# State-space loop of an eight-core four-stage block: one 640-column scan in place of two, another layout of the PSUM banks, another order in the set-up, and constants made on chip

## The chip, the cores and the metric

The kernel runs on all 8 cores of one Trainium2 chip. Each core runs the same program on its own piece of the data, and no core waits for another. The metric is device microseconds (us) of the slowest core; lower is better.

## The reference, cut to what matters

Four sequences of 1024 tokens by 128 channels pass through four blocks: a state-space layer (`_L0_attn`), a mixture of experts (`_L0_ffn`), a dynamic convolution (`_L1_attn`) and six layers of windowed attention with a feed-forward network (`_L1_ffn`). The change touches the first block alone, and the loading of constants ahead of it:

```python
x_dbl = einsum('bld,ed->ble', u, W_x)            # u: layer-normed input
dt_raw, B_sel, C_sel = x_dbl[..., :64], x_dbl[..., 64:80], x_dbl[..., 80:]
dt = softplus(einsum('blr,dr->bld', dt_raw, W_dt) + b_dt)
A = -exp(A_log)                                   # 128 channels x 16 states
A_bar = exp(dt[..., None] * A)
dB_u = (dt * u)[..., None] * B_sel[:, :, None, :]
h[l] = A_bar[l] * h[l-1] + dB_u[l]                # an associative scan over the 1024 tokens
y = einsum('bldn,bln->bld', h, C_sel)             # sum over the 16 states
return y + u * D_param
```

So there are 16 independent recurrences (states) per channel; each needs its decays `A_bar`, its inputs `dB_u`, a scan along time, a product with C, and a sum over the states.

## The kernel before, in words

**Tiling.** Channels lie on the 128 partitions, time along the columns. Each sequence is split over two cores. A core needs the outputs of its last 640 columns only (`MAIN`); the 384 columns ahead of them (`PRE`) serve to bring the state up to where its outputs begin. For those 384 columns no scan is run: the kernel needs only the one state value at their end. `dt_pre` is summed from one column to the next once in the set-up (the scan on line 348), so that exp(A x sum) in a column is the whole decay from that column to the end of the 384, and the state is a weighted sum: `before(n)` multiplies the decays by the inputs and adds them up in one VectorE instruction (line 361, tile `weighed`, with its sum in `h_pre`).

**Start.** SyncE issues the loads one by one (line 2147 and after): the first half of the input x (512 columns), `centre`, `mean`, `eps`, the second half of x, `hot`, then the weights of this stage. `eps` is a 128x4 table of constants. All engines wait for `norm_loaded` to reach 48 (three loads of 16) before they begin. Meanwhile TensorE runs 11 matmuls on a tile of zeros (`keep_busy`, line 107), which nothing reads. Then comes a layer norm of two chunks of 512 columns (`norm_pass`): TensorE centres a chunk (line 136), ScalarE squares it (152), TensorE averages (140), ScalarE takes a logarithm with `eps` as bias and an exponential (157, 159), VectorE multiplies (169, `u_norm`).

**Set-up of the state-space stage** (`ssm_stage`). For each of two chunks TensorE makes `raw` (line 231) and the B and C rows (line 235), in the order raw 0, B/C 0, raw 1, B/C 1. ScalarE copies them out in the same order (301, 303), behind a load of its softplus table (298). TensorE multiplies `raw` by `w_dt` (245), ScalarE applies the softplus (308, tiles `dt_pre` and `decay`), VectorE splits B and C into bf16 parts (342 to 345), sums `dt_pre` (348) and makes `dtu` = dt x u (352), GpSimd its first 384 columns (406). TensorE runs 9 more `keep_busy` matmuls (line 247) before the first product of the loop.

**The loop over 16 states.** It is written out engine by engine, and each engine runs its part in the order in which it is written. For state n:

- TensorE spreads row n of B over all partitions, `b_mm(n)`, into banks 4 and 5 (line 265), and the row of C, 320 columns each into banks 6 and 7 (line 284). `y_mm` (line 256) adds up the products with C through an identity matrix, 320 columns each in banks 2 and 3.
- ScalarE copies B out, `b_keep(n)` (line 319, 1024 columns, tile `b_rep`, double-buffered), and makes the decays by an exponential (line 328), 512 columns into bank 0 and 512 into bank 1. Bank 0 so holds the 384 columns ahead and the first 128 of the 640.
- GpSimd makes `dbu` = `dtu` x `b_rep` (line 413, 1024 columns, double-buffered). Of state 0 it makes 512 columns, and VectorE the other 512 (line 355).
- VectorE runs `before(n)` (361), then `by_c(n-1)`, the product of the state before with C (line 385, tile `hc`), then the scan of state n in two pieces: 128 columns from bank 0 (`scan(n, 0)`, line 377), 512 from bank 1 (`scan(n, 1)`, line 377), the second started from the last column of the first.

What one engine waits for: the exponentials of state n wait until the scan piece of state n-1 that reads their bank has ended; `dbu` of state n waits for the scan of state n-2 (its buffer); `c_mm(n)` waits for `by_c(n-1)`. After the last state VectorE adds `u x D` (line 396, `x_b`), and the next layer norm begins.

## Time and profile before

| what | us |
|---|---|
| median of 3 runs | 780.16 |
| lowest and highest of them | 780.01 and 876.04 |
| the profiled execution's own time | 779.73 |
| its span on the slowest core (core 0), first to last instruction | 778.0 |
| spans of the 8 cores | 776.7 to 778.0 |

The trace is that of core 0. The span begins with its first instruction; 1.73 us of the profiled execution's time lie outside it. The state-space stage with the norm ahead of it takes the first tenth of the span; the rest belongs to code that the change does not touch. All times of instructions below are us from the start of that span.

### The profile page before, as it was taken

The numbers are of one execution on the slowest core, as the hardware profiler recorded it, in microseconds if no ns is written. First come the engines' busy times: TensorE is split into PE (matmuls) and PEld (weight loads), VectorE is DVE, ScalarE is ACT, GpSimd is POOL, SyncE is SP. The second block draws the span as 40 slices with busy tenths as digits, with TensorE's granted clock in tenths as the row PEclk, the third lists the DMA queues.
The fourth block names the chain that finished last, engine by engine and source line by source line (L and its number), as shares of the span: only waits on it lengthen the run. The fifth ranks groups of instructions, "written<-read, shape, count | busy, mean of one in ns | idle before, by whom it ended". The sixth has DMA issues, their size and how long they took to land.

```text
span 778.0 us, 16700 instructions; the slowest of 8 cores (776.7 to 778.0 us)
## 1 busy us (share of the span) xinstructions
PE 729.7 (94%) x5948; PEld 532.5 (68%) x5948; DVE 588.3 (76%) x1059; ACT 620.4 (80%) x1191; POOL 445.3 (57%) x276
## 2 busy tenths in 40 slices
PE   8767999997977899999999999999999999999986
PEld 2334777885744577777777777777777777777864
DVE  3897332587858888888888888888888888888442
ACT  5775847785446889889988899899988998999863
POOL 2885021468859676666556686656565686655410
PEclk9999999999999999999999999999999999999999
DMA  7911100002530010012000310013000200000000
GB/s 187 317 58 54 56 0 2 1 1 94 185 109 1 2 55 2 1 56 90 2 1 2 89 58 1 3 55 91 1 1 2 84 1 2 1 2 1 2 2 18
DMA packets 13975, 32.87 MB, mean 42 GB/s; under 512 B 3340, under 2 KB 5932, under 8 KB 12356
## 3 DMA queue, kind: packets, MB, share of 16 engines
q1 hardware_dynamic: 13892, 31.79, 13.1%
q8 instruction: 49, 0.80, 0.4%
q14 instruction: 34, 0.28, 0.1%
HBM read 27.26 MB, written 4.52 MB: 41 GB/s over the span
## 4 chain that ended last, share of the span: by engine, by line
PE 72%; POOL 6%; issue 6%; DVE 3%; ACT 3%; POOLq 0%; DVEq 0%; ACTq 0%
PE banks L1897 13%; PE banks L1664 13%; PE banks L1809 7%; PE banks L1875 7%; PE banks L1759 6%; PE banks L1958 5%; PE banks L522 4%; PE banks L544 4%; PE banks L1860 3%; POOL tap_acc L865 3%; PE banks L1989 2%; POOL qk_rot L1724 1%; POOL qk_rot L1717 1%; PE banks L1740 1%; PE banks L1928 1%
## 5 line engine op out<-in xcount | busy, mean ns | idle before, releaser
L1844 POOL TENSOR_TENSOR prob<-prob,row_inv 128x1024 f32<-128x1024 f32 x30 | 57.1, 1903 | 159.2 <-DVE row_inv L1839 159.2
L1717 POOL TENSOR_TENSOR qk_rot<-qk_rot,rot_b 128x1024 f32<-128x1024 f32 x60 | 142.1, 2369 | 7.8 <-DVE rot_b L1711 7.8
L1724 POOL TENSOR_TENSOR qk_rot<-qk_rot,rnorm 128x1024 f32<-128x1024 f32 x60 | 114.3, 1906 | 27.5 <-ACT rnorm L1688 27.5
L1897 PEld LDWEIGHTS banks<-y_t,w_vo 128*128 128x128 f32 x960 | 118.0, 191 | 15.8 <-issue 13.3
L1897 PE MATMUL banks<-y_t,w_vo 128*128 128x128 f32 x960 | 127.8, 277 | 0.6 <-ACT y_t L1634 0.5
L1664 PE MATMUL banks<-w_qk,x_a 128*128 128x512 f32 x240 | 121.8, 609 | 3.8 <-DVE rot_b L1711 3.7
L1710 DVE TENSOR_TENSOR qk_rot<-banks,rot 128x512 f32<-128x512 f32 x120 | 82.8, 690 | 22.2 <-ACT qk_sq L1670 22.1
L1670 ACT ACTIVATE qk_sq<-banks 128x512 f32<-128x512 f32 x120 | 71.7, 597 | 24.0 <-PE banks L1664 22.7
L1711 DVE TENSOR_TENSOR rot_b<-banks,rot 128x512 f32<-128x512 f32 x120 | 81.6, 680 | 0.0
L1963 ACT ACT_TABLE_LOAD x60 | 77.0, 1283 | 1.1
L1759 PE MATMUL banks<-ident,qk_rot 128*128 128x128 f32 x480 | 73.2, 276 | 2.3 <-issue 1.0
L1677 DVE TENSOR_REDUCE norm_sq<-qk_sq 128x16 f32<-128x1024 f32 x60 | 72.8, 1213 | 0.8
L1634 ACT ACTIVATE q_z<-banks 64x512 f32<-64x512 f32 x120 | 70.5, 588 | 2.9 <-PE banks L1759 1.1
L1759 PEld LDWEIGHTS banks<-ident,qk_rot 128*128 128x128 f32 x480 | 54.5, 141 | 26.6 <-issue 24.1
L1809 PE MATMUL banks<-k_t,q_z 128*64 128x64 f32 x1920 | 69.6, 226 | 2.9 <-ACT banks L1799 2.9
L1809 PEld LDWEIGHTS banks<-k_t,q_z 128*64 128x64 f32 x1920 | 61.3, 138 | 12.5 <-ACT banks L1799 8.2
L1875 PE MATMUL banks<-prob_t,x_keys 64*128 64x512 f32 x240 | 67.7, 641 | 0.8 <-ACT prob_t L1634 0.6
L1958 PEld LDWEIGHTS banks<-xn,w 128*128 128x128 f32 x360 | 42.4, 179 | 25.6 <-issue 25.6
L1664 PEld LDWEIGHTS banks<-w_qk,x_a 128*128 128x128 f32 x240 | 38.9, 192 | 26.9 <-issue 16.6
L1958 PE MATMUL banks<-xn,w 128*128 128x128 f32 x360 | 53.0, 283 | 1.1 <-DVE xn L1945 0.8
L573 ACT ACTIVATE moe_hid<-banks,evec 128x256 f32<-128x256 f32 (+1 forms) x96 | 35.7, 436 | 22.9 <-PE banks L522 21.7
L1634 ACT ACTIVATE y_t<-banks 128x512 f32<-128x512 f32 x90 | 50.5, 595 | 2.8 <-PE banks L1875 1.8
(201 smaller groups left out, 1436.2 us busy)
## 6 DMA issues: line engine op xcount, KB each, us to landing
w_qk<-in_w_qk SPq DMA_DIRECT2D x6, 1024.0 KB, 6.5
vo_mem<-vo_out SPq DMA_DIRECT2D x8, 512.0 KB, 4.1
w_vo<-vo_mem SPq DMA_DIRECT2D x4, 1024.0 KB, 6.1
wv_t<-in_wv_t SPq DMA_DIRECT2D x12, 256.0 KB, 2.9
w_o<-in_w_o SPq DMA_DIRECT2D x12, 256.0 KB, 3.5
w_up<-in_w_up SPq DMA_DIRECT2D x1, 2048.0 KB
w_dn<-in_w_dn SPq DMA_DIRECT2D x1, 2048.0 KB
w<-in_w SPq DMA_DIRECT2D x6, 341.0 KB, 3.3
```

What stands on the lines that cost most here:

```text
L1634: return nc.scalar.activation(out, src, ACT.Copy)
L1664: nc.tensor.matmul(bank[j % 2][:, :], x_a[:, blk(n)], w_qk[:, layer % 2, j * BANK:(j + 1) * BANK], start=True, stop=True).then_inc(S["proj ...
L1710: nc.vector.tensor_tensor(by_half(qk_rot[:, u, part]), raw, table(0), ALU.mult)
L1711: nc.vector.tensor_tensor(by_half(rot_b[:, part]), raw[:, :, ::-1, :], table(2 * DH), ALU.mult).then_inc(S["crossed%d" % j], 1)
L1717: nc.gpsimd.tensor_tensor(both, both, rot_b[:, side * INNER:(side + 1) * INNER], ALU.add).then_inc(S["rope%d" % side], 1)
L1724: nc.gpsimd.tensor_tensor(heads, heads, rnorm[:, u, side * HEADS:(side + 1) * HEADS].unsqueeze(2).broadcast_to([P, HEADS, DH]), ALU.mult). ...
L1759: ins = nc.tensor.transpose(turn_bank(u, 1 + j)[:, m * P:(m + 1) * P], qk_rot[:, u, (4 * j + m) * P:(4 * j + m + 1) * P], ident[:, :])
L1809: ins = nc.tensor.matmul(scores[64 * hpl:64 * hpl + 64, (2 * hpp + w2) * 2 * WIN:(2 * hpp + w2 + 1) * 2 * WIN], q_z[:, u, hp, w, :, :].rea ...
L1875: ins = nc.tensor.matmul(out_bank(u, w2)[:, :], x_keys[64 * w2:64 * w2 + 64, g % 3, wb, :], prob_t[64 * w2:64 * w2 + 64, wb, :, :].rearran ...
L1897: ins = nc.tensor.matmul(out_bank(u, 6)[:, 0:BLK], w_vo[:, layer % 2, HP * r + hp, :], y_t[:, i, :], start=(i == 0), stop=(i == HEADS - 1))
L1958: ins = nc.tensor.matmul(ffn[0:m, j * BLK:(j + 1) * BLK], w1[:, s, col + r:col + r + m], xn[:, :], start=True, stop=True)
L1963: act.preload_act_table_set(name)
```

## The change

Six edits, in words, with the names used above:

1. The decays are made in two other pieces: 384 columns (those ahead) into bank 2 (`a_behind`), and 640 columns in one exponential that runs over banks 0 and 1 (`a_abar`).
2. One scan of 640 columns per state, reading both banks, replaces the two.
3. C's 640 columns lie in the last 128 columns of bank 2 and all of bank 3, next to the decays of the 384 columns. Since TensorE, ScalarE and VectorE then all use bank 2, two waits come in: ScalarE's 384-column exponential of state n waits for `before(n-1)` (`a_sum`) and for the first C product of state n-1 (`a_c_mm`), and the first C product of all waits for `before(0)`. The sum over states moves to banks 6 and 7, as 512 and 128 columns.
4. In the set-up TensorE makes B/C 0, B/C 1, raw 0, raw 1, and ScalarE copies in that order, with the load of its softplus table behind the first copy. `b_keep(0)` no longer waits for the scan of `dt_pre` and the negated `A`; the exponential behind it does.
5. Of state 0, VectorE makes 640 columns of `dbu` (before 512) and GpSimd 384 (before 512), and GpSimd no longer waits for VectorE's `dtu` for these.
6. `eps` is written by four memsets of one column each on VectorE, not loaded, and TensorE runs 7 `keep_busy` matmuls ahead of the first norm, not 11.

Cut to its core:

```diff
-        raw_mm(0)
         bc_mm(0)
+        bc_mm(1)
+        raw_mm(0)
         raw_mm(1)
-        bc_mm(1)
...
-            for half in range(2):
-                ins = nc.tensor.matmul(bank[2 + half][:, 0:HALF], k.ident[:, :],
-                                       hc[:, n % 2, half * HALF:(half + 1) * HALF], start=(n == 0),
-                                       stop=(n == N_ST - 1))
+            for to, at in ((bank[6], slice(0, most)), (bank[7][:, 0:few], slice(most, MAIN))):
+                ins = nc.tensor.matmul(to, k.ident[:, :], hc[:, n % 2, at], start=(n == 0), stop=(n == N_ST - 1))
...
+            if n == 0:
+                pe.wait_ge(S["a_sum"], 1)
             need(pe, S["a_hc"], n)
...
+            for to, at in ((bank[2][:, BANK - few:BANK], slice(PRE, PRE + few)), (bank[3], slice(PRE + few, SLEN))):
+                nc.tensor.matmul(to, pick[:, N_ST + n, :], bc3[:, at], start=True, stop=True).then_inc(S["a_c_mm"], 1)
...
-            for c in range(NCH):
-
-                need(act, S["a_scan"], NCH * (n - 1) + c + 1)
-                nc.scalar.activation(bank[c][:, :], decay[:, c * BANK:(c + 1) * BANK], ACT.Exp,
-                                     scale=a_neg[:, n:n + 1]).then_inc(S["a_abar"], 1)
+            need(act, S["a_sum"], n)
+            need(act, S["a_c_mm"], 2 * n - 1)
+            nc.scalar.activation(bank[2][:, 0:PRE], decay[:, 0:PRE], ACT.Exp, scale=a_neg[:, n:n + 1]).then_inc(S["a_behind"], 1)
+            need(act, S["a_scan"], n)
+            nc.scalar.activation(k.banks[:, 0:MAIN], decay[:, PRE:SLEN], ACT.Exp, scale=a_neg[:, n:n + 1]).then_inc(S["a_abar"], 1)
...
+        def scan(n):
+
+            dve.wait_ge(S["a_abar"], n + 1)
+            dve.wait_ge(S["a_sum"], n + 1)
+            if n == 0:
                 dve.wait_ge(S["a_dtu"], 2)
+            need(dve, S["a_hc"], n - 1)
+            nc.vector.tensor_tensor_scan(h[:, n % 2, :], k.banks[:, 0:MAIN], dbu[:, n % 2, PRE:SLEN], h_pre[:, n % 2:n % 2 + 1],
+                                         ALU.mult, ALU.add).then_inc(S["a_scan"], 1)
...
-            keep_busy(nc, pe, k.idle, k.bank[7], 11)
+            keep_busy(nc, pe, k.idle, k.bank[7], 7)
...
+            for column, value in enumerate((EPS, 2.0, -TINY, TINY)):
+                nc.vector.memset(k.eps[:, column:column + 1], value).then_inc(G["zeros_made"], 1)
```

VectorE in a repeat of the loop, before: two rows of `h` (line 377) stand behind each `hc`.

```order
L361 SCALAR_TENSOR_TENSOR weighed,h_pre<-banks,dbu 128x384 [waits a_dbu,a_abar]
L385 TENSOR_TENSOR hc<-h,banks 128x640 [waits a_c_mm,a_scan]
L377 SCALAR_TENSOR_TENSOR h<-banks,h_pre,dbu 128x128 [waits a_hc,a_sum,a_abar]
L377 SCALAR_TENSOR_TENSOR h<-banks,h,dbu 128x512 [waits a_scan,a_dtu,a_abar]
L361 SCALAR_TENSOR_TENSOR weighed,h_pre<-banks,dbu 128x384 [waits a_dbu,a_abar]
```

And VectorE in the same place of the changed program (lines are those of the changed file):

```order
L360 SCALAR_TENSOR_TENSOR weighed,h_pre<-banks,dbu 128x384 [waits a_dbu,a_behind]
L378 TENSOR_TENSOR hc<-h,banks 128x640 [waits a_c_mm,a_y_mm,a_scan]
L371 SCALAR_TENSOR_TENSOR h<-banks,h_pre,dbu 128x640 [waits a_hc,a_sum,a_abar]
```

The scan of 128 and that of 512 columns have become one of 640; the wait of the second for the first (`a_scan`) is gone, and `weighed` waits for the exponential of its own bank.

ScalarE from the end of the first norm to the second repeat, before (`bc` is the copy of B and C, `b_rep` that of one spread row of B, `banks<-decay` the exponentials):

```order
L297 ACTIVATE a_neg<-avec 128x16 [waits ssm_loaded]
L298 ACT_TABLE_LOAD
L301 ACTIVATE raw<-banks 64x512 [waits a_raw_mm]
L303 ACTIVATE bc<-banks 96x512 [waits a_bc_mm]
L301 ACTIVATE raw<-banks 64x512 [waits a_raw_mm]
L303 ACTIVATE bc<-banks 96x512 [waits a_bc_mm]
...
L319 ACTIVATE b_rep<-banks 128x1024 [waits a_ready,a_b_mm,a_gap,a_dt]
L328 ACTIVATE banks<-decay,a_neg 128x512 x2
L319 ACTIVATE b_rep<-banks 128x1024 [waits a_b_mm]
L319 ACTIVATE b_rep<-banks 128x1024 [waits a_dbu,a_dtu,a_b_mm]
L328 ACTIVATE banks<-decay,a_neg 128x512 [waits a_scan] x2
```

The same stretch of the changed program:

```order
L294 ACTIVATE a_neg<-avec 128x16 [waits ssm_loaded]
L297 ACTIVATE bc<-banks 96x512 [waits a_bc_mm]
L300 ACT_TABLE_LOAD
L297 ACTIVATE bc<-banks 96x512 [waits a_bc_mm]
L303 ACTIVATE raw<-banks 64x512 [waits a_raw_mm] x2
...
L316 ACTIVATE b_rep<-banks 128x1024 [waits a_b_mm,a_dt]
L326 ACTIVATE banks<-decay,a_neg 128x384 [waits a_exp,a_gap]
L328 ACTIVATE banks<-decay,a_neg 128x640
L316 ACTIVATE b_rep<-banks 128x1024 [waits a_b_mm]
L316 ACTIVATE b_rep<-banks 128x1024 [waits a_dbu,a_dtu,a_b_mm]
L326 ACTIVATE banks<-decay,a_neg 128x384 [waits a_c_mm,a_sum]
L328 ACTIVATE banks<-decay,a_neg 128x640 [waits a_scan]
```

Both copies of `bc` stand ahead of those of `raw`, and the table load between the two; in the loop, the two exponentials of 512 columns have become one of 384, with waits for C's product and for `before`, and one of 640, with the wait for the scan.

## Rows read from the trace of the kernel before

**Rows 1.** The chain that ended last, at the loop's end: start, us, what.
```profile
71.34 0.83 DVE hc L385
72.17 0.04 issue
72.21 1.34 PE banks L256 x4
```

**Rows 2.** One repeat in order of time: start, us, engine, line, what [idle before <-releaser].
```profile
38.22 0.53 DVE L361 SCALAR_TENSOR_TENSOR weighed<-banks,dbu 128x384 f32<-128x384 f32 x1
38.34 0.69 ACT L328 ACTIVATE banks<-decay,a_neg 128x512 f32<-128x512 f32 x1 [0.73 <-DVE h L377]
38.45 2.35 POOL L413 TENSOR_TENSOR dbu<-dtu,b_rep 128x1024 f32<-128x1024 f32 x1 [0.64 <-DVE h L377]
...
38.67 0.82 DVE L385 TENSOR_TENSOR hc<-h,banks 128x640 f32<-128x640 f32 x1
...
39.41 0.48 DVE L377 TENSOR_TENSOR_SCAN h<-banks,h_pre,dbu 128x128 f32<-128x128 f32 x1
...
39.55 0.45 PE L284 MATMUL banks<-bc,pick 96*128 96x320 bf16 x2 [1.04 <-DVE hc L385]
...
39.83 1.24 PE L256 MATMUL banks<-hc,ident 128*128 128x320 f32 x4
...
40.02 1.28 DVE L377 TENSOR_TENSOR_SCAN h<-banks,h,dbu 128x512 f32<-128x512 f32 x1
...
41.22 0.53 DVE L361 SCALAR_TENSOR_TENSOR weighed<-banks,dbu 128x384 f32<-128x384 f32 x1
```

**Rows 3.** Groups by line, 26 to 70 us: count | busy us, mean ns | idle before.
```profile
L413 POOL TENSOR_TENSOR dbu<-dtu,b_rep 128x1024 f32<-128x1024 f32 x15 | 35.3, 2354 | 8.9 <-DVE h L377 8.7
L328 ACT ACTIVATE banks<-decay,a_neg 128x512 f32<-128x512 f32 x29 | 20.1, 692 | 11.4 <-DVE h L377 11.4
L377 DVE TENSOR_TENSOR_SCAN h<-banks,h,dbu 128x512 f32<-128x512 f32 x15 | 19.3, 1284 | 2.0
...
L319 ACT ACTIVATE b_rep<-banks 128x1024 f32<-128x1024 f32 x13 | 13.1, 1004 | 0.0
```

**Rows 4.** From the set-up into state 1, in order of time.
```profile
17.84 2.12 PE L107 MATMUL banks<-idle 128*128 128x512 bf16 x9
...
20.21 1.55 DVE L352 TENSOR_TENSOR dtu<-decay,u_norm 128x640 f32<-128x640 f32 x1
...
20.51 1.02 ACT L319 ACTIVATE b_rep<-banks 128x1024 f32<-128x1024 f32 x1 [0.57 <-PE banks L265]
...
21.90 4.19 POOL L413 TENSOR_TENSOR dbu<-dtu,b_rep 128x512 f32<-128x512 f32 x2 [0.81 <-DVE dtu L352]
...
22.65 1.01 ACT L319 ACTIVATE b_rep<-banks 128x1024 f32<-128x1024 f32 x1
...
26.21 0.54 DVE L361 SCALAR_TENSOR_TENSOR weighed<-banks,dbu 128x384 f32<-128x384 f32 x1
```

**Rows 5.** The start of the program, in order of time.
```profile
1.31 4.87 PE L107 MATMUL banks<-idle 128*128 128x512 bf16 x11 [1.31 <-POOL idle L2194]
...
1.66 0.42 SPq L2147 DMA_DIRECT2D mean<-in_mean  x1
...
2.60 0.43 SPq L2147 DMA_DIRECT2D u_full<-in_x  x1
...
5.67 0.65 PEld L136 LDWEIGHTS banks<-u_full,centre 128*128 128x128 f32 x2 [0.39 <-DMA eps<-in_eps]
...
5.98 2.51 PE L136 MATMUL banks<-u_full,centre 128*128 128x512 f32 x4
...
8.40 1.98 PE L140 MATMUL banks<-nsq,mean 128*128 128x512 f32 x4
```

**Rows 6.** DMA issues of 2 to 6 us: count, KB each, median us to landing.
```profile
u_full<-in_x SPq DMA_DIRECT2D x1, 256.0 KB, 3.8
mean<-in_mean SPq DMA_DIRECT2D x1, 64.0 KB, 2.3
```

More of the change, by code:

```diff
@@ L269, in tensor @@
         b_mm(0)
-        keep_busy(nc, pe, k.idle, bank[2], 5)
+        keep_busy(nc, pe, k.idle, bank[6], 5)
         b_mm(1)
-        keep_busy(nc, pe, k.idle, bank[2], 4)
+        keep_busy(nc, pe, k.idle, bank[6], 4)
         for n in range(N_ST):
@@ L276, in tensor @@
             if n == 1:
-                keep_busy(nc, pe, k.idle, bank[2], 7)
+                keep_busy(nc, pe, k.idle, bank[6], 7)
             if n == N_ST - 2:
@@ L280, in tensor @@
                 keep_busy(nc, pe, k.idle, bank[4], 4)
+            if n == 0:
+                pe.wait_ge(S["a_sum"], 1)
             need(pe, S["a_hc"], n)
-            for half in range(2):
-                at = PRE + half * HALF
-                ins = nc.tensor.matmul(bank[6 + half][:, 0:HALF], pick[:, N_ST + n, :], bc3[:, at:at + HALF],
-                                       start=True, stop=True)
-            ins.then_inc(S["a_c_mm"], 1)
+            for to, at in ((bank[2][:, BANK - few:BANK], slice(PRE, PRE + few)), (bank[3], slice(PRE + few, SLEN))):
+                nc.tensor.matmul(to, pick[:, N_ST + n, :], bc3[:, at], start=True, stop=True).then_inc(S["a_c_mm"], 1)
             if n >= 1:
@@ L297, in scalar @@
         nc.scalar.activation(a_neg[:, :], avec[:, 0:N_ST], ACT.Exp).then_inc(S["a_exp"], 1)
-        act.preload_act_table_set("softplus")
+        for c in range(NCH):
+            act.wait_ge(S["a_bc_mm"], c + 1)
+            nc.scalar.activation(bc3[:, c * BANK:(c + 1) * BANK], bank[6 + c][0:96, :],
+                                 ACT.Copy).then_inc(S["a_hi"], 1)
+            if c == 0:
+                act.preload_act_table_set("softplus")
         for c in range(NCH):
@@ L350, in vector @@
         dve.wait_ge(S["a_dt"], 3)
[L351 removed]
+        main = slice(PRE, SLEN)
         nc.vector.tensor_tensor(dtu[:, main], decay[:, main], u_all[:, main], ALU.mult).then_inc(S["a_dtu"], 1)
@@ L354, in vector @@
         dve.wait_ge(S["a_b"], 1)
-        nc.vector.tensor_tensor(dbu[:, 0, second], dtu[:, second], b_rep[:, 0, second], ALU.mult).then_inc(S["a_dtu"], 1)
+        nc.vector.tensor_tensor(dbu[:, 0, main], dtu[:, main], b_rep[:, 0, main], ALU.mult).then_inc(S["a_dtu"], 1)
         def before(n):
-            dve.wait_ge(S["a_abar"], NCH * n + 1)
+            dve.wait_ge(S["a_behind"], n + 1)
             dve.wait_ge(S["a_dbu"], n + 1)
-            nc.vector.scalar_tensor_tensor(out=weighed[:, :], in0=bank[0][:, 0:PRE], scalar=1.0, in1=dbu[:, n % 2, 0:PRE],
+            nc.vector.scalar_tensor_tensor(out=weighed[:, :], in0=bank[2][:, 0:PRE], scalar=1.0, in1=dbu[:, n % 2, 0:PRE],
```

68 lines of the change are left out of this document (25 added, 43 removed).

## The prediction

> **What bounds the kernel now.** I read the chain of waits first, to see where the touched part ends: it leaves the loop through VectorE's last product with C at 71.34 and TensorE's sum over states at 72.21 [rows 1]. What follows is untouched code that waits for this sum, so a microsecond won ahead of 72.21 should be a microsecond at the end; nothing behind 66 us on core 0 waits for a load. Next I read one repeat of the loop in order of time [rows 2]. The reader is to see that VectorE is never idle in it: `before` starts at 38.22, the product with C at 38.67, the short scan at 39.41, the long one at 40.02, `before` again at 41.22. The repeat is 3.00 us = 0.45 + 0.74 + 0.61 + 1.20, all of it VectorE. Each step is a little shorter than its duration, since the next instruction starts before the last columns are out, except the 0.61: the short scan lasts 0.48, and the long one starts 0.13 after its end, since it waits for the last column. ScalarE and GpSimd have slack: before each first exponential 0.73, before each `dbu` 0.64 [rows 2]. Last I read the groups of the loop [rows 3] for durations, and the start and set-up [rows 4 to 6].
>
> **The scan (edits 1, 2).** The long scan costs 1.284 for 512 columns [rows 3], the short 0.48 for 128 [rows 2], so a column costs (1.284 - 0.48)/384 = 0.0021 and one scan of 640 columns 1.284 + 128 x 0.0021 = 1.55. Started to the next start it is 1.20 + 0.27 = 1.47, against 0.61 + 1.20 = 1.81. VectorE's repeat becomes 0.45 + 0.74 + 1.47 = 2.66. Bounds: no dearer than the two durations one after the other, 0.48 + 1.28 = 1.76 (a repeat of 2.87), and I see no way below 1.53. I take 1.55, since two points on a line are near to it.
>
> **What is late next in the loop.** I follow each engine from the end of the scan of state n-1, called 0; `before(n)` starts at -0.08.
>
> GpSimd: `dbu` starts 0.15 after the scan's end (40.02 + 1.28 = 41.30; in the repeat shown 38.45 for a scan that ended at 38.30) and lasts 2.35 [rows 2, 3]. VectorE takes it up 0.12 later: the two first ones end at 21.90 + 4.19 = 26.09 and `before(1)` starts at 26.21 [rows 4]. From that start to the end of the next scan it is 0.45 + 0.74 + 1.55 = 2.74. This circle goes through two states, because `dbu` has two buffers: (0.15 + 2.35 + 0.12 + 2.74)/2 = 2.68. It is just longer than VectorE's own 2.66, so I take 2.68 for a repeat. In the kernel before the same circle is 5.70 long against 6.00, so it does not show.
>
> ScalarE: 512 columns of exponential cost 0.692 and 1024 of copy 1.004 [rows 3]; the slope of both is about 0.0008 a column, which gives 0.59 for 384 and 0.80 for 640 columns. The 640 start at 0.04 (38.34 after 38.30) and end at 0.84; the scan that needs them starts at 1.11, so they are hidden with 0.27 to spare. This is the cover that is thinner than before: then only the second bank waited for the whole scan. Behind them come `b_keep`, to 1.8, and the 384 columns, to 2.4; `before` needs those at 2.60. The new wait for C's product costs nothing if this order holds: `by_c(n-1)` ends near 1.2, TensorE's C product starts 0.06 after it and its first half is out 0.3 later, near 1.55, before ScalarE comes to it at 1.8. What queues behind that wait is the 640-column exponential, and the scan waits for it.
>
> TensorE: C's products 0.45 and the sum over states 1.24 [rows 2], B's products some 0.6, together 2.3 of 2.68. The sum over states ends 0.25 before `by_c` needs it. As 512 and 128 columns it has the same columns, but passes of 128 are shorter than the load of the next weights; I allow 0.1, which shows only once, behind the last state (bounds 0 and 0.25).
>
> **The sum for the loop.** `before(1)` starts at 26.21 now. The repeats from there to `before(15)` are 14; they now take 3.00 and will take 2.68: -0.32 x 14 = -4.45. From `before(15)` to the last product with C it is 71.34 less 68.22 (26.21 + 14 x 3.00 = 68.21) = 3.12, and will be 2.78: -0.34. Together -4.8.
>
> **Where the loop starts (edits 3 to 5).** B/C first lets VectorE's splitting of B and C begin earlier, by the place of one copy in ScalarE's row at least. But what releases the first B product is TensorE's own row of 9 fill matmuls, 17.84 to 19.96 [rows 4], and these start behind the `w_dt` products, which are no earlier: TensorE still has the same four products ahead of them, and ScalarE copies `raw` last, now behind both copies of B and C. So the first copy of B stays at 20.51, within 0.05. Behind it ScalarE runs exponentials of 384 and 640 columns in place of twice 512, the same columns, and the second copy of B stays at 22.65 [rows 4]. GpSimd's `dbu` of state 1 needs that copy, takes 2.35, and so `before(1)` stays at 26.21 + 0.05, although `before(0)` comes some 0.4 earlier. That is why the set-up's new order earns nothing: the cover is the fill, then `b_keep(1)`. Bounds: -0.4 (that of `before(0)`) and +0.5 (a copy that waits for the table load of 1.28 more than I reckon).
>
> Here a rule bears on edit 5. The row: VectorE's 640-column `dtu`, both inputs in SBUF, took 1.55 beside GpSimd [rows 4], where the product with C of as many columns, one input in a PSUM bank, takes 0.82, and GpSimd's `dbu` in the loop stays at 2.35 however VectorE runs beside it [rows 2, 3]. The Trainium skill, page "SBUF — State Buffer", section "Who interferes with whom", says that a VectorE instruction with two SBUF inputs contends with GpSimd for a shared read interface, and that one with at most one SBUF input does not. By that rule, the loop's denser VectorE does not slow `dbu` (my 2.68 holds), and in state 0 one of the two parts of `dbu` waits for the other, some 0.8: the copy of B is out at 21.53, VectorE's part ends 0.82 later at 22.35, GpSimd's at 23.2 or so, and the copy that its `dbu` of state 1 waits for is out at 22.65 + 1.01 = 23.66 [rows 4]; by the opposite reading (sharing without regard to inputs), `dbu` in the loop would grow, which is the second rival below.
>
> **The start (edit 6).** The first centring matmul starts at 5.98, when the 11 fill matmuls are through (1.31 + 11 x 0.427 = 6.0); its weights had waited for `eps` until 5.67 [rows 5]. With 7 the fill ends at 1.31 + 2.99 = 4.30; `mean` lands at 1.66 + 2.3 = 3.96 [rows 5, 6], the four memsets are done by 1.3. So chunk 0 starts 1.68 earlier. Chunk 1 of x lands at 2.60 + 3.8 = 6.4 now and is issued 0.47 earlier, so near 5.9. TensorE is at its lower level here: 0.427 for 512 bf16 columns is 1.2 GHz, and chunk 0 takes 0.85 a pass; later fill takes (2.12 - 0.2)/9 = 0.21, which is 2.4 GHz [rows 4, 5]. On core 0 the level rose within chunk 0's second pass, near 7.3, after 6 us of work without a gap. If it rises then again, chunk 0 runs from 4.30 to 6.0, chunk 1 from 6.0 to 7.5, and the averaging starts at 7.55 in place of 8.40 [rows 5]. That is -0.85; chunk 1 may land up to 0.3 later, and I take -0.8 (bounds: 0, if chunk 1 or the level eats it all, and -1.1).
>
> **The sum.** -0.8 (start) + 0.05 (set-up) - 4.8 (loop) + 0.1 (last sum over states) = -5.45. Against the profiled execution's own 779.73 this is 774.3. The two close runs before, 780.01 and 780.16, lie 0.3 to 0.4 above it, so I predict a median of 774.7, 0.7% less. About 2% is what a measurement of this kernel can tell from no change, so this counts as no change.
>
> **Rivals.** (a) The start gives nothing: chunk 1 lands no earlier, or the level rises later by as much as chunk 0 gained. For it: the loads share the engines. Against: `eps` held three things. It gives 774.7 + 0.8 = 775.5.
>
> (b) GpSimd becomes the bound in earnest, by contention or a later hand-over. For it: its circle has only 0.02 more than VectorE's. Against: its durations are the same all through the loop [rows 3]. With 0.2 more for each `dbu` a repeat is 2.78 and the time 774.7 + 15 x 0.1 = 776.2.
>
> (c) The long scan costs as much as the two, or ScalarE's 640 columns come late because the wait for C's product holds them. A repeat of 2.87 gives 774.7 + 15 x 0.19 = 777.5. For it: the 0.27 and 0.2 to spare. Against: each step of that order has its row.
>
> (d) Slower: TensorE's clock. With 4 of 11 fill matmuls gone, the level does not rise before the loop on the slowest core. Its place is from chunk 1 of the norm to the first B product: some 2 + 2 + 8 + 2 f32 passes on the path at 0.43 more each and 9 fills at 0.21 more make 14 x 0.43 + 9 x 0.21 = 7.9, which gives 782.6. It decides from about 13 slow passes on. Against: TensorE keeps working, on x itself, from 4.30, and the level had risen by the time the averaging ran: its four f32 passes took 1.98, or 0.44 each [rows 5], where chunk 0's took 0.85.
> The Trainium skill, page "TensorE: Matmul & The Clock Gate", section "What's actually happening", says that the lower clock is the default and that activity lifts it; by that rule less fill can only delay the rise. The trace agrees as far as it goes: the level rose only after work.
>
> **Chances.** Forecast, with its own spread of 774.0 to 775.3: 0.58. (a) 0.16, (b) 0.12, (c) 0.10, (d) 0.04. The range that leaves out under 2 in 10 reaches from 773.2 (the set-up's -0.4 and the start's -1.1, with some noise) to 777.2, most of the way to (c). All cases lie within 2% of 780.16 (764.6 to 795.8), so: faster by over 2% 0.01, within 2% 0.97, slower 0.02.
>
> **What would show it.** In the changed profile: one scan a state of 1.55; 14 repeats of 2.66 to 2.70 on VectorE; `dbu` of 2.35 with some 0.33 idle ahead of each; `before(1)` about 25.4, and from there the last product with C some 40.3 later (14 x 2.68 + 2.78); the first averaging matmul near 7.6. The prediction is wrong if the repeat is above 2.75 or below 2.6, if VectorE waits for `banks` in the loop, if `before(1)` moves by more than the start does, or if the time saved at the loop's end is not there at the end of the program.

## The result, and the profile after

| | kernel before | changed kernel |
|---|---|---|
| median, us (11 runs each) | 779.95 | 777.68 |
| lowest, us | 779.60 | 776.83 |
| the profiled execution | 779.73 | 776.84 |
| its span on the slowest core | 778.0 (core 0) | 775.1 (core 2) |

The ratio is 0.9968, with a 95% interval of 0.9959 to 0.9977; ratios leave out executions in which the cores of a die ran long at a lower clock, such as one of 876.04 us of the kernel before. It is no change by 2%, but the gain is 2.3 us where 5.45 were forecast, and 777.68 lies above the range of 773.2 to 777.2.

The spans of the eight cores of the changed kernel, with the clock that TensorE was granted:

```profile
core 0: 772.3 us, clock 0.997
core 1: 774.1 us, clock 0.993
core 2: 775.1 us, clock 0.995
core 3: 772.5 us, clock 0.995
core 4: 773.7 us, clock 0.992
core 5: 774.0 us, clock 0.995
core 6: 772.8 us, clock 0.995
core 7: 771.4 us, clock 0.999
```

The cores spread over 3.7 us; before, they spread over 1.3 (776.7 to 778.0). Core 0, whose rows the prediction used, went from 778.0 to 772.3, 5.7 us less. The metric takes the slowest core, and this is another one now.

**The loop on core 0**, groups by line between 26 and 66 us (count | busy us, mean ns | idle before):

```profile
L405 POOL TENSOR_TENSOR dbu<-dtu,b_rep 128x1024 f32<-128x1024 f32 x14 | 33.0, 2359 | 4.6 <-DVE h L371 4.6
L371 DVE TENSOR_TENSOR_SCAN h<-banks,h_pre,dbu 128x640 f32<-128x640 f32 x15 | 23.1, 1543 | 0.0
...
L328 ACT ACTIVATE banks<-decay,a_neg 128x640 f32<-128x640 f32 x14 | 11.2, 798 | 6.5 <-DVE h L371 6.5
L360 DVE SCALAR_TENSOR_TENSOR weighed<-banks,dbu 128x384 f32<-128x384 f32 x15 | 8.2, 546 | 0.6 <-POOL dbu L405 0.6
L326 ACT ACTIVATE banks<-decay,a_neg 128x384 f32<-128x384 f32 x14 | 8.1, 578 | 1.2 <-PE banks L283 1.1
```

Against [rows 3]: one scan of 1.543 for those of 0.48 and 1.284; `dbu` still 2.36, with 4.6/14 = 0.33 idle ahead of each, where it had 0.6. VectorE's 0.6 of waiting for GpSimd is one wait, ahead of `before(1)`; behind it VectorE is never idle. Two repeats in order of time, on the same core:

```profile
46.95 0.56 DVE L360 SCALAR_TENSOR_TENSOR weighed<-banks,dbu 128x384 f32<-128x384 f32 x1
...
47.14 2.36 POOL L405 TENSOR_TENSOR dbu<-dtu,b_rep 128x1024 f32<-128x1024 f32 x1 [0.29 <-DVE h L371]
...
47.44 0.82 DVE L378 TENSOR_TENSOR hc<-h,banks 128x640 f32<-128x640 f32 x1
...
48.17 1.54 DVE L371 TENSOR_TENSOR_SCAN h<-banks,h_pre,dbu 128x640 f32<-128x640 f32 x1
...
49.63 0.53 DVE L360 SCALAR_TENSOR_TENSOR weighed<-banks,dbu 128x384 f32<-128x384 f32 x1
...
49.85 2.36 POOL L405 TENSOR_TENSOR dbu<-dtu,b_rep 128x1024 f32<-128x1024 f32 x1 [0.36 <-DVE h L371]
```

From `weighed` to `weighed` it is 2.68 us, for the 3.00 of [rows 2]. GpSimd's two idle times, 0.29 and 0.36, alternate, and from one `dbu` to the next it is 2.66 and 2.71 in turn: this is the circle through two states that the prediction described.

**The start and the loop's beginning on core 2**, the slowest, in order of time:

```profile
5.11 3.78 PE L136 MATMUL banks<-u_full,centre 128*128 128x512 f32 x4 [0.63 <-DMA mean<-in_mean]
...
8.69 2.62 PE L140 MATMUL banks<-nsq,mean 128*128 128x512 f32 x4
...
11.98 0.69 DVE L169 TENSOR_TENSOR u_norm<-banks,nrstd 128x512 f32<-128x512 f32 x1 [10.93 <-ACT nrstd L159]
...
27.11 2.62 PE L107 MATMUL banks<-idle 128*128 128x512 bf16 x6
...
27.68 0.82 DVE L378 TENSOR_TENSOR hc<-h,banks 128x640 f32<-128x640 f32 x1
...
29.52 0.74 PE L283 MATMUL banks<-bc,pick 96*128 96x128 bf16 x2
...
29.93 0.58 ACT L326 ACTIVATE banks<-decay,a_neg 128x384 f32<-128x384 f32 x1 [1.41 <-PE banks L283]
```

And the first two of these rows on core 0:

```profile
4.93 2.77 PE L136 MATMUL banks<-u_full,centre 128*128 128x512 f32 x4 [0.44 <-DMA mean<-in_mean]
...
7.61 1.98 PE L140 MATMUL banks<-nsq,mean 128*128 128x512 f32 x4
```

Two things are to be seen. First, the centring starts at 4.93 and 5.11 and not at 4.30, and what it waited for is `mean`. Second, on core 2 four centring passes take 3.78, against 2.51 in [rows 5] and 2.77 on core 0: TensorE stays at 1.2 GHz through both chunks, the averaging starts at 8.69 against core 0's 7.61, and `u_norm` comes at 11.98. Later on the same core six fill matmuls inside the loop take 2.62, or 0.43 each, which is 1.2 GHz again. C's product could start when `hc` is out, at 28.50, but stands behind these fill matmuls until 29.52, and ScalarE's 384 columns wait 1.41 for it. The windows of core 2 against those of core 7, the fastest (us of the window, busy time of each engine, then the granted clock in the column PEclk):

```profile
24.00:27.00 3.00, 1.49 (x7) 0.62 (x8) 2.11 (x3) 2.30 (x4) 2.57 (x2) 1.00 0.90 267
27.00:31.00 4.00, 3.94 (x11) 1.83 (x10) 3.21 (x5) 2.59 (x4) 3.31 (x3) 0.57 0.98 324
```

```profile
24.00:27.00 3.00, 2.40 (x12) 1.07 (x13) 2.44 (x5) 2.67 (x4) 3.00 (x2) 1.00 0.93 279
27.00:31.00 4.00, 3.31 (x15) 1.63 (x13) 4.00 (x6) 3.00 (x5) 3.02 (x3) 1.00 0.98 333
```

Core 2's clock is 0.57 between 27 and 31 us. From `before(1)` to the last product with C it needs 41.40, as do cores 4 and 6; the other five need 40.36.

**Where the time went.** I measured four stretches on each core: up to the first `u_norm`; from there to `before(1)`; the loop up to its last product with C; and the rest, from `x_b` on (the 2.26 us between the last two are equal in both kernels). The kernel before has three profiled executions (the one shown, e1 and e16), the changed one also (the one shown, e10 and e17). The means:

| us | start | set-up | loop | rest | span |
|---|---|---|---|---|---|
| before, 24 cores | 10.53 | 15.17 | 45.24 | 704.30 | 777.50 |
| changed, 24 cores | 10.46 | 15.22 | 40.80 | 704.61 | 773.35 |
| before, the slowest core of each | 10.94 | 15.17 | 45.29 | 704.32 | 777.97 |
| changed, the slowest core of each | 11.96 | 15.22 | 41.40 | 704.12 | 774.97 |

The mean core gains 4.15 us and the slowest 3.0. The loop gives 4.4 and 3.9 of it; the start gives 0.1 on the mean core and costs 1.0 on the slowest. (Where no clock falls, the loop's stretch goes from 45.12 to 40.36, or -4.76.) The three profiled executions of the changed kernel (776.84, 776.92, 776.48) are also among its quickest, so the last 0.7 us between them and the median lie in executions without a trace.

### The profile page after: what moved, and what is told of

It reads as the page before. It is cut to its first block, busy times and chain, and to the rows that moved or that the text cites. A ratio compares the mean times of both kernels' runs of the same rounds, so it can differ in the third digit from the quotient of the medians.

```text
span 775.1 us, 16674 instructions; the slowest of 8 cores (771.4 to 775.1 us)
## 1 busy us (share of the span) xinstructions
PE 729.8 (94%) x5939; PEld 531.2 (69%) x5944; DVE 585.6 (76%) x1047; ACT 620.0 (80%) x1191; POOL 445.3 (57%) x276
## 3 DMA queue, kind: packets, MB, share of 16 engines
HBM read 27.26 MB, written 4.52 MB: 41 GB/s over the span
## 4 chain that ended last, share of the span: by engine, by line
PE 73%; POOL 6%; issue 6%; DVE 3%; ACT 3%; POOLq 0%; DVEq 0%; ACTq 0%
PE banks L1889 13%; PE banks L1656 13%; PE banks L1801 8%; PE banks L1867 7%; PE banks L1751 6%; PE banks L1950 5%; PE banks L514 4%; PE banks L536 4%; PE banks L1852 3%; POOL tap_acc L857 3%; PE banks L1981 2%; POOL qk_rot L1716 1%; POOL qk_rot L1709 1%; PE banks L1732 1%; PE banks L1912 1%
```

## The experiments

Ratios are to the kernel before on the same chip. Its medians were 780.53 (e1 to e4), 783.82 (e5 to e8), 781.5 (e9 to e12) and 780.32 (e13 to e15); beside e16 and e17 it ran once, in 781.70. e5, e9, e16 and e17 are one execution each, so that the argument rests on their traces.

### Which half of the change costs: e1, e2, e3

e1 is the kernel before once more. e2 is the changed loop with the old start and the old order of the set-up:

```diff
-        bc_mm(0)
-        bc_mm(1)
-        raw_mm(0)
-        raw_mm(1)
+        raw_mm(0)
+        bc_mm(0)
+        raw_mm(1)
+        bc_mm(1)
...
-            load([(k.centre[:, :], dram["centre"]), (k.mean[:, :], dram["mean"])], "norm_loaded")
+            load([(k.centre[:, :], dram["centre"]), (k.mean[:, :], dram["mean"]), (k.eps[:, :], dram["eps"])], "norm_loaded")
...
-            keep_busy(nc, pe, k.idle, k.bank[7], 7)
+            keep_busy(nc, pe, k.idle, k.bank[7], 11)
```

e3 is the kernel before with edit 6 alone, the last two pieces the other way round, and the four memsets.

> The kernel before, once more, for the spans and granted clocks of its 8 cores in many executions. Theory A (the change makes the start depend on when TensorE's clock rises, and the slowest of 8 cores takes the latest): the 8 spans of one execution lie within 2 us of each other in most executions, as in the profiled one (776.7 to 778.0). Theory B (the spread of the cores is as large before as after, and the loop's gain is lost elsewhere): spans spread by 3 to 5 us, and a slowest core 1.5 or more above the median core.

> The loop's edits alone (banks, one scan, dbu of state 0), with the start (eps loaded, 11 fill matmuls) and the set-up's order of the kernel before. Theory A: the loop gives its 4.8 less 0.1 whatever the start, so the time is 780.0 - 4.7 = 775.3, below the changed kernel's 777.7, with spans of the cores as close as before. Theory B (the loop is worth only some 2.5 us at the end of the program): 777.5 to 778.

> The start's edit alone (eps by memset, 7 fill matmuls) in the kernel before. Theory A: on the slowest core it costs, since the clock rises late on some core: 780.5 to 782.5, with single cores 1 to 2 us above the others. Theory B: a gain of 0.4 to 0.8, so 779.2 to 779.6.

e1: 780.36, ratio 0.9997 [0.9988, 1.0006]. e2: 776.76, 0.9949 [0.9936, 0.9961]. e3: 781.66, 1.0011 [1.0002, 1.0021]. So with the start edit alone the kernel is slower by about a microsecond, and the loop without it is worth 3.8. In e3 the first `u_norm` is at 11.86 or later on four cores, and on core 6 at 13.75; in e1 it is at 10.91 or earlier on all eight. Core 6 of e3, in order of time:

```profile
1.31 3.17 PE L107 MATMUL banks<-idle 128*128 128x512 bf16 x7 [1.31 <-POOL idle L2196]
...
6.74 3.78 PE L136 MATMUL banks<-u_full,centre 128*128 128x512 f32 x4 [2.25 <-DMA mean<-in_mean]
...
10.31 2.96 PE L140 MATMUL banks<-nsq,mean 128*128 128x512 f32 x4
```

TensorE does nothing for 2.25 us, and its passes are at 1.2 GHz until past 12. e2 lies between the times of the two theories.

Not all of e3's microsecond is the start's. On each of its eight cores the loop takes 0.41 more than in the kernel before (45.53 for 45.12 where no clock falls), though no instruction of the loop was edited, and it is one step of one repeat: the gap between the two scans of state 3 is 0.54, where it is 0.13 in the others (states are counted from 0). Core 3 of e3:

```profile
32.42 0.48 DVE L377 TENSOR_TENSOR_SCAN h<-banks,h_pre,dbu 128x128 f32<-128x128 f32 x1
33.44 1.28 DVE L377 TENSOR_TENSOR_SCAN h<-banks,h,dbu 128x512 f32<-128x512 f32 x1 [0.54 <-DVE h L377]
```

e9, below, has the same gap in the same repeat on all its cores; the changed kernel has none. What makes it is not known, as no run tests it. The starts of the eight cores, which the traces show by themselves, carry the argument.

### What the loop's gain is made of: e5, e9

e5 is the changed kernel with the scan in two pieces again, of the same columns as before (`a_scan` then counts twice a state, and the waits on it are doubled). e9 adds ahead of the second piece two waits that the kernel before has there, which are both long met. The edit shown is e9's; e5 lacks the waits for `a_dtu` and `a_abar`:

```diff
-            nc.vector.tensor_tensor_scan(h[:, n % 2, :], k.banks[:, 0:MAIN], dbu[:, n % 2, PRE:SLEN], h_pre[:, n % 2:n % 2 + 1],
+            nc.vector.tensor_tensor_scan(h[:, n % 2, 0:BLK], k.banks[:, 0:BLK], dbu[:, n % 2, PRE:BANK], h_pre[:, n % 2:n % 2 + 1],
                                          ALU.mult, ALU.add).then_inc(S["a_scan"], 1)
+            dve.wait_ge(S["a_dtu"], 2)
+            dve.wait_ge(S["a_abar"], n + 1)
+            dve.wait_ge(S["a_scan"], 2 * n + 1)
+            nc.vector.tensor_tensor_scan(h[:, n % 2, BLK:MAIN], k.banks[:, BLK:MAIN], dbu[:, n % 2, BANK:SLEN],
+                                         h[:, n % 2, BLK - 1:BLK], ALU.mult, ALU.add).then_inc(S["a_scan"], 1)
```

> The changed kernel with its scan cut again in two, 128 and 512 columns, in the new layout of the banks, and all else as changed. Theory (the loop gained by the second scan's fixed cost and its wait): VectorE's repeat goes from 2.68 back to 3.00, and the stretch from before(1) to the last product with C from 40.36 to 45.1 us. Rival (the banks' layout or the single exponential gave part of it): a repeat of 2.75 to 2.95.

> The run with the scan in two pieces, and two more waits ahead of the second piece, for semaphores long reached (a_dtu, a_abar), as the kernel before has them there. Theory (of the 0.32 that a repeat lost, 0.1 was the time that VectorE spends on waits for long reached semaphores ahead of the second scan): the gap between the two scans goes from 0.03 to 0.13 again and the repeat from 2.90 to 3.00. Rival (the 0.1 came from the layout of the banks or the single exponential): the gap stays at 0.03 and the repeat at 2.90.

VectorE in a repeat of e5 (core 3):

```profile
37.84 0.82 DVE L381 TENSOR_TENSOR hc<-h,banks 128x640 f32<-128x640 f32 x1
38.57 0.48 DVE L371 TENSOR_TENSOR_SCAN h<-banks,h_pre,dbu 128x128 f32<-128x128 f32 x1
39.09 1.28 DVE L374 TENSOR_TENSOR_SCAN h<-banks,h,dbu 128x512 f32<-128x512 f32 x1
40.28 0.53 DVE L360 SCALAR_TENSOR_TENSOR weighed<-banks,dbu 128x384 f32<-128x384 f32 x1
```

And of e9:

```profile
38.75 0.82 DVE L383 TENSOR_TENSOR hc<-h,banks 128x640 f32<-128x640 f32 x1
39.48 0.48 DVE L371 TENSOR_TENSOR_SCAN h<-banks,h_pre,dbu 128x128 f32<-128x128 f32 x1
40.09 1.28 DVE L376 TENSOR_TENSOR_SCAN h<-banks,h,dbu 128x512 f32<-128x512 f32 x1
41.29 0.53 DVE L360 SCALAR_TENSOR_TENSOR weighed<-banks,dbu 128x384 f32<-128x384 f32 x1
```

Start to start the short scan takes 0.52 in e5 and 0.61 in e9, which is the value of before [rows 2]; a repeat is 2.90 and 3.00. The theory had e5 back at 3.00; it was the rival's range, 2.75 to 2.95, that e5 met, and e9 says what the rest was. So of the 0.32 us that a repeat lost, 0.22 are the merging of the scans and 0.10 are two waits that had been met long ago, some 0.05 each. The wait of one piece for the other's last column, to which the prediction gave 0.13, costs 0.04. e5 ran in 782.92 beside 783.82, e9 in 781.88 beside 781.5.

### More fill: e4, e6, e7, e8

All four are the changed kernel. The first edit shown is e4's; e8 has all of them. e4 has 11 fill matmuls at the start for 7, e6 has 9. e7 has 11 and six more where the loop begins; e8 adds three to the four ahead of the router of the second block.

```diff
-            keep_busy(nc, pe, k.idle, k.bank[7], 7)
+            keep_busy(nc, pe, k.idle, k.bank[7], 11)
...
-        keep_busy(nc, pe, k.idle, bank[6], 4)
+        keep_busy(nc, pe, k.idle, bank[6], 7)
...
+            if n == 0:
+                keep_busy(nc, pe, k.idle, bank[6], 3)
...
-        keep_busy(nc, pe, k.mask[:, 0, :], bank[3], 4)
+        keep_busy(nc, pe, k.mask[:, 0, :], bank[3], 7)
```

> The changed kernel with 11 fill matmuls ahead of the first norm in place of 7, and nothing else. Theory A: TensorE works without a gap until the norm, the clock has risen by the end of the second chunk on all cores, and the time is 775.0 to 775.8 although the norm starts at 6.0 again. Theory B (the fill is not what matters): the norm starts up to 1 us later and the time is 777.7 to 778.5.

> The changed kernel with 9 fill matmuls ahead of the first norm (7 in it, 11 in the run before). Theory A (it is the gap between the fill and the data that lets the clock rise late): with 9, to about 5.2 us, there is no gap on most cores, the norm starts up to 0.8 earlier than with 11, and the time is 776.2 to 776.8. Theory B (it is the number of fills that counts): between 776.6 and 777.7, so near 777.2.

> The changed kernel with 11 fills ahead of the norm, and with 3 more fill matmuls behind the second product of B and 3 behind the first of C, where TensorE stood idle 0.66 and 0.84 us. Theory A (the clock falls in the first states on one to three cores of eight, and costs each 1.05 us): no core shows a stretch from before(1) to the last product with C over 40.5, and the share of executions and cores at a mean clock of 0.993 or less goes down. The time is 776.0 to 776.6, not lower, since a fall behind the loop sets the slowest core. Theory B: no core's stretch changes, 776.6 or more.

> As the run before, and with 7 fill matmuls in place of 4 ahead of the router's product, where in two earlier runs (loop alone, 11 fills) five cores of 16 fell to the lower clock at 80 to 84 us and came out 2 us later. Theory A: these falls go away for 0.6 us on every core, the slowest core gains 0.5 to 1.5, and the time is 775.2 to 776.2. Theory B (the clock falls there for another reason than idle time just ahead): the falls stay, and the time is 776.8 to 777.4.

e4: 776.63, 0.9948 [0.9935, 0.9960], which neither theory had (775.0 to 775.8, or 777.7 and above). e6: 779.45, 0.9937 [0.9924, 0.9949]. e7: 779.37, 0.9939 [0.9923, 0.9954]. e8: 778.96, 0.9938 [0.9925, 0.995]. On the chip of e6 to e8, cores 0 to 3 ran at a lower clock in one or both of two dense stretches of the untouched code in every kernel traced there; core 3 of e8 shows it so (columns as above):

```profile
90.00:108.00 18.00, 18.00 (x70) 12.31 (x69) 5.05 (x13) 7.38 (x19) 2.90 (x4) 0.84 0.00 0
...
146.00:164.00 18.00, 18.00 (x129) 15.91 (x128) 8.51 (x19) 13.19 (x31) 7.88 (x10) 0.85 0.00 1
```

Those four cores set the time there, so the three ratios agree whatever the start did, and can't tell the fills apart. What can is the traces: the loop takes 40.33 to 40.38 on all eight cores of e4, e7 and e8, and 41.38 on one of e6. The three route fills bring nothing outside the interval.

### The same on an even chip: e10, e11, e12, e15

e10 is the changed kernel again, e11 and e15 are e7's kernel, and e12 is e6's with the loop's six fills.

> The changed kernel once more, on the same chip as the next two, so that these can be compared with it. Theory A: as in its first runs, cores with the clock late at the start or falling between 24 and 28 us, and a slowest core some 2.4 above the median core; 0.4% below the kernel before at most.

> The changed kernel with 11 fills ahead of the norm and 6 more in the first states, again. Theory A (start and first states are where the slowest core loses its gain): 1.0 to 1.8 us below the run before on this chip, its clock never low between 9 and 30 us on any core, and every core's stretch from before(1) to the last product with C at 40.4. Theory B (the clock's falls only move to later places): within 0.5 us of the run before.

> As the run before with 9 fills ahead of the norm. Theory A: the norm starts up to 0.8 earlier on cores whose data is there, and nothing is lost, so 0 to 0.6 below the run with 11. Theory B (with 9 some core rises late again): 0.3 to 1.5 above it.

> The same kernel as e11, unchanged, as the measure for e14 on the same chip: ratio to the kernel before 0.992 to 0.995. Both theories say the same of it.

e10: 778.23, 0.9960 [0.9947, 0.9973]. e11: 776.17, 0.9935 [0.9923, 0.9948]. e12: 776.89, 0.9942 [0.9929, 0.9955]. e15, on another chip: 776.77, 0.9958 [0.9945, 0.9971], a little less gain than expected. More fill gives back 2.1 us from e10 to e11, a little more than expected; on the chip of e15 it is 0.7 (to e13, the changed kernel with one load moved), which the intervals don't separate. With 9 at the start, two cores of e12 raise the clock late (`u_norm` at 12.7), and its time is 0.7 above e11's. e11's kernel was 0.4 to 0.65% below the kernel before in its three measurements; those of e4, e6, e8 and e12 are not told from it.

It still falls short of what the loop gained, for a third reason. Core 6 of e15, its slowest at 775.4, and core 7 at 771.7, in the second block's router and first expert:

```profile
80.00:84.00 4.00, 4.00 (x15) 3.25 (x15) 0.00 (x0) 1.35 (x3) 0.00 (x0) 0.58 0.10 36
```

```profile
80.00:84.00 4.00, 3.93 (x22) 3.14 (x22) 0.39 (x2) 2.61 (x7) 0.00 (x0) 1.00 0.12 44
```

Core 6 gets 15 matmuls done there for 22. Its rest of the program takes 707.1, core 7's 703.3. In the kernel before, the rest is 703.9 to 704.6 on all of 24 cores (the one shown, e1, e16), none of which has a fall in this place (nor has any core of e3); with the new loop it is 703.2 to 707.1 (chips other than that of e6 to e8). Of the changed kernel's three profiled executions e17 has such a fall on three cores; e11 and e15 have it on three and two, e2 and e4 on two and three. And core 4 of e9, whose loop takes 45.55 as the old one does, has it in the same code, which runs there at 85 to 89 us (clock 0.57, a rest of 706.8): so the short loop is not needed for it. Alone it costs some 1.5: core 3 of e15, with it and one later fall, has a rest of 705.8, core 0, with the later one only, 704.3.

### What made the start slow: e13, e14, e16, e17

The runs of the changed kernel showed `mean` landing 2.3 to 4.3 us after its issue, where the kernel before shows 2.0 to 2.6. e13 and e14 test whether the second half of x, now issued right behind it, is to blame: they put the small load of `hot` in the place that `eps` had, e13 in the changed kernel, e14 in that of e15.

```diff
+            load([(k.hot[:, :].bitcast(U16), dram["hot"])], "hot_loaded")
             load([(k.u_full[:, second], dram["x"][:, second])], "input_loaded1")
-            load([(k.hot[:, :].bitcast(U16), dram["hot"])], "hot_loaded")
```

> The changed kernel with one edit: the 6 KB load of `hot` is issued ahead of the second half of x, in the place that the load of `eps` had. Theory S (spacing): `mean` landed late because the 256 KB of x's second half are issued right behind it; with a small load between, `mean` lands 2.0 to 2.6 us after its issue on all eight cores, as in the 16 core traces of the kernel before, the first norm matmul starts at or before 4.6 on every core, and the slowest of u_norm(0) over the cores is no later than 10.9; the time is 0.4 to 1.5 us below that of the changed kernel (its 23 to 24 hundredths per cent ratio near 0.9965 becomes 0.994 to 0.9955). Theory F (few fills): what costs the microsecond is the fills that are gone, and `mean` lands late for another reason or lands early without help to the clock; then some cores still raise the clock only behind 8.5 us, u_norm(0) on the slowest core is at 11.3 or later, and the time is within 0.4 of the changed kernel's.

> The version with 11 matmuls of fill at the start and six more in the loop's beginning, with `hot` issued ahead of the second half of x. Theory S: `mean` lands 2.0 to 2.6 us after its issue, well ahead of the end of the fill at 6.0, so that the first norm matmul starts at 6.0 or before on all cores (in e11 it was 6.76 and 6.99 on two), u_norm(0) is at 11.05 or earlier on all of them, and the slowest core is 0.2 to 0.6 shorter than in e15. Theory F: no difference from e15 within 0.2.

e13: 777.43, 0.9966 [0.9954, 0.9979]. e14: 776.93, 0.9955 [0.9942, 0.9968], which is e15 within its interval. The theory of the spacing is refuted. In e13 `mean` still lands 3.4 to 4.0 after its issue on every core, `u_norm` is later than 11.9 on seven of eight, and the time is the changed kernel's.

So the row of before was read again. In it the 64 KB of `mean` land after 2.3 and the 2 KB of `eps` behind it after 3.5 us (core 0):

```profile
eps<-in_eps SPq DMA_DIRECT2D x1, 2.0 KB, 3.5
```

The three loads add to one semaphore, each in parts, 16 in all. e16 and e17 give each a semaphore of its own (two that are used for nothing else at that time), in the kernel before and in the changed one:

```diff
-            load([(k.centre[:, :], dram["centre"]), (k.mean[:, :], dram["mean"]), (k.eps[:, :], dram["eps"])], "norm_loaded")
+            load([(k.centre[:, :], dram["centre"])], "norm_loaded")
+            load([(k.mean[:, :], dram["mean"])], "stored")
+            load([(k.eps[:, :], dram["eps"])], "conv_loaded")
```

> The kernel before, in which `centre`, `mean` and `eps` each count on a semaphore of their own (they shared one); the loads and their order are as they were. Theory C (count): a load adds to its semaphore in 16 parts, and where three loads share one, the profile's landing of the first two is the moment at which 16 and 32 are reached, to which parts of later loads contribute; only the last one's landing (3.0 to 4.1 for the 2 KB of `eps`) is a true one. Then `mean`, alone on its semaphore, is shown to land 3.0 to 4.0 us after its issue on most of the eight cores, though nothing else has changed. Theory L (load): `mean` really lands 2.0 to 2.6 after its issue in this order of loads, and shows that here too. The time is that of the kernel before within 1 us by both.

> The changed kernel, in which `centre` and `mean` each count on a semaphore of their own. Theory C: `centre`, which showed 2.3 to 2.9 where it shared its semaphore, is shown at 2.7 to 3.8, and `mean` stays at 2.8 to 4.3 or so, as it was the last on the shared one already. Theory L: `centre` stays at 2.2 to 2.9. The time is that of the changed kernel within 1.5 us by both.

In e16, loads and their order as before, `mean` is shown at 3.4 to 3.7 on all eight cores. Core 0:

```profile
centre<-in_centre SPq DMA_DIRECT2D x1, 64.0 KB, 2.4
mean<-in_mean SPq DMA_DIRECT2D x1, 64.0 KB, 3.5
...
eps<-in_eps SPq DMA_DIRECT2D x1, 2.0 KB, 3.2
```

So the 2.3 of [rows 6] is hardly when `mean` landed. By theory C it is the moment at which the shared semaphore reached 32, with parts of `eps` among them. The other runs bear it out: where `mean` is alone on its semaphore or the last on it (16 executions, 128 cores), it is shown at 2.28 to 5.30, 3.4 in the median, and on a single core below 2.7; where `eps` follows on the same semaphore (before, e1, e2), at 2.0 to 3.0. `centre` moves less than expected: 2.3 to 3.0 in e16, and 2.4 to 3.3 in e17, where on four cores it stays below the 2.7 that I had named. The times are 779.79 and 776.48, as their kernels'.

Late rise of the clock, counted over the profiled cores (all four centring passes at 1.2 GHz, which puts the first `u_norm` at 11.36 or later): with the old start 0 of 32 (before, e1, e2, e16); with 7 fills and no load of `eps` 22 of 56 (the changed kernel, e3, e5, e9, e10, e13, e17), and core 7 of e3 has it fall at 8 us, behind 1.28 idle; with 9 fills 2 of 16 (e6, e12); with 11 fills 1 of 48 (core 0 of e4; the others are of e7, e8, e11, e14, e15). Three more cores with 11 fills have a late `u_norm` (11.30 to 11.54) at full clock: there `mean` landed 5.1 to 5.3 after its issue, and the centring began at 6.75 to 6.99. Over all these cores the first `u_norm` comes at 10.56 in the mean with the old start, at 10.92 with 7 fills and at 10.52 with 11; the slowest core of an execution has it at 10.97, 12.45 and 11.29. So the fills that were taken away are what costs, and dropping the load of `eps` earns nothing that these runs show.

## Why the prediction was wrong, point by point

- **The loop: right in kind and size.** A scan of 1.543 (said: 1.55), a repeat of 2.69 (2.68) and 40.36 from `before(1)` to the last product with C (40.3) on every core whose clock stood. ScalarE's 640 columns take 0.80 as reckoned, `dbu` stays at 2.36, so rivals (b) and (c) are out. The Trainium skill, page "SBUF — State Buffer", section "Who interferes with whom", says that a VectorE instruction with at most one SBUF input does not contend with GpSimd; the trace agrees, with `dbu` at 2.36 beside the denser VectorE. In state 0, where VectorE's part of `dbu` has two SBUF inputs, GpSimd's 384 columns beside it took 1.64 (core 0), against 2.36 for 1024 in the loop. The reason given for part of the gain was wrong: the gap of 0.13 between the scans was mostly the two met waits (e5, e9). The 0.1 for the last sum over states did not show: from the last product with C to `x_b` it is 2.26 in both kernels.
- **The set-up: right.** From the first `u_norm` to `before(1)` 15.22, for 15.16: +0.06 where +0.05 was said. `before(0)` comes 0.23 earlier relative to `u_norm` (12.45 for 12.68, forecast some 0.4), and it earns nothing, for the reason given.
- **The start: the step that failed, -0.8 predicted, +1.0 on the slowest core** (the mean core: -0.1). "`mean` lands at 1.66 + 2.3 = 3.96" rested on a row of a shared semaphore; in the median of the 128 cores it lands 3.4 after its issue, near 5.1. So the centring started near the 4.30 of the prediction on one core of eight (4.28, core 6, where `mean` did land after 2.28), and on the others at 4.52 to 5.20, behind a gap on TensorE. Next, "if it rises then again" took the level's rise near 7.3 for granted, "after 6 us of work without a gap", yet the prediction took four fills away and the late `mean` opened a gap. With 7 fills the rise comes late on 22 of 56 cores, with 11 on 1 of 48 though `mean` is as late there. On core 0 the term came out all the same, by luck: centring began 0.63 later than forecast, but the level rose near 6.6 (an estimate from its passes) and not 7.3, so that the averaging started at 7.61 (said: 7.55) and `u_norm` came 0.79 earlier. The late rise is of the kind of rival (d), which had a chance of 0.04; its price was 7.9 by 14 slow passes and 9 fills, while here the level is up again well before the loop, so that it costs one to two microseconds (3 once). By the rule of the Trainium skill that the prediction put beside (d), page "TensorE: Matmul & The Clock Gate", section "What's actually happening", the lower clock is the default and activity lifts it, so that less fill can only delay the rise; the counts agree, while single cores differ either way: core 4 of the changed kernel has its four centring passes at full clock from 5.04 on, where the kernel before's core 0 rose near 7.3.
- **"A microsecond won ahead of 72.21 should be a microsecond at the end": true on core 0, not of the metric.** Core 0 won 5.5 at `x_b` (68.10 for 73.59) and 5.7 at its end. On others the granted clock falls in the loop, and there a fall costs more than it did. In the loop at 24 to 31 us it happened to 6 of 24 cores of the kernel before, and to 10 of 24 of the changed one; it costs 1.05 now and cost 0.5 then, because of a wait that edit 3 brought in. In both kernels slow fill matmuls then hold C's product (to 27.64 on core 1 of the kernel before, where `hc` was out at 26.66). Before, no exponential waited for it; now ScalarE's 384 columns do, and `before` waits for them (core 2 above). The 0.2 that the prediction gave this wait does not cover it. With six more fills there it happened to none of 48 cores (e7, e8, e11, e12, e14, e15). That the six do it is not shown: e4, with 11 fills at the start alone, has no such fall on eight cores either, e6 with 9 has one, and e2, with the old start and set-up, has two. A fall at 80 to 84 costs some 1.5, and the cores that have it reach a rest of 705.5 to 707.1 (chips other than that of e6 to e8). Later falls can cost as much: core 1 of the changed kernel, without a fall there, stands at 0.57 from 175 to 183 us and has a rest of 706.4.
- **The wrong reader's choice behind both:** all rows were of core 0 in one execution. A gain was credited to the slowest of eight as if all moved alike. With 8 cores, an event of 1 to 2 us that strikes each in three to five cases of ten is in nearly every execution's time.
- **The sum by measurement**, for the slowest cores of the profiled executions: start +1.0, set-up +0.05, loop -3.9, rest -0.2, together -3.0, for a forecast of -5.45. Of the 2.4 between them the start makes 1.8 and the loop 0.9, and the rest and the last sum over states give 0.3 back. The medians lie another 0.5 apart, in executions without a trace.

Open: why the clock falls in the router on some cores. The code there is the same in all kernels and only earlier with the short loop; with it 15 of 80 cores have the fall (chips other than that of e6 to e8), with a loop of the old length 1 of 40. The profiled execution of e8, with the three route fills, has no fall there, but that of e7 without them has none either, so they are not shown to help. Nor is it known why `mean` lands as late as 5.3 on some cores, where the gap in e3's loop comes from, and where the untraced executions lose their last 0.7 us.

## What to carry to other kernels

When the metric is the slowest of many cores, read the spread between the cores ahead of the change and after, and price what strikes one core in three as if it always struck. Fill and idle time at a program's start are one thing: before fill is taken away, look at what the first real matmul waits for, and read its landing from a load that is alone on its semaphore or the last on it. On an engine that is never idle, waits that are long met are worth removing.

## What the runs showed of the hardware that was not expected

- A met wait ahead of an instruction of a busy VectorE costs some 0.05 us: two of them (e9) lengthen the step from one scan to the next from 0.52 to 0.61.
- At the program's start a 2 KB load takes as long to land as one of 64 KB (3.1 to 4.0 against 3.4 to 3.7 us on the eight cores of e16), and the same 64 KB landed 2.28 to 5.30 after their issue from core to core.
- Where loads share a semaphore, the profile's landing of all but the last of them can be too early: 2.0 to 3.0 us for `mean` ahead of `eps`, 3.4 to 3.7 with a semaphore of its own (e16).
- Four instructions more ahead of the loop (e3) came with a gap of 0.41 us on VectorE, in one step of the same repeat on all eight cores.
- Two runs of one program differ in where the clock falls on each core, and a fall's place sets its price: 0.5 or 1.05 in the loop, by which loop it is, and some 1.5 in the router.
- On one of the chips, one die's clock was 0.84 and 0.85 in two dense stretches (core 3 of e8), where it stood at 1.00 on the other die and on the other chips.
